# Four places of a three-part attention and mixing kernel: fillers at the front, the last division, whole value products, the last pair's transposes

## What was changed

At the front, six unused matmuls stand ahead of the first scores, and batch 0's value projection moves from segment 1 to segment 4 of the first step, with unused matmuls in its old place. The last group's quotient is taken from PSUM by VectorE (a reciprocal and a product) instead of a copy by ScalarE and a power and a product by GpSimd. In the pairs the value product is issued in one block, and the two heads of a row tile are transposed by one VectorE instruction. The last pair's probabilities are transposed by TensorE and kept by VectorE and ScalarE; its value product takes them from there. The reciprocals of the last three pairs go over VectorE, the last output products stand ahead of the mixing of batch 2, and that mixing is put among the work of batch 3.

```diff
...
@@ -518,7 +520,7 @@
                 t_order += [("A", b - 1)] if own and g == 3 and b > 0 else []
                 t_order += [("LN", b + 1)] if own and g == 2 and b + 1 < B else []
                 t_order += [("F", 0)] if s == STEPS - 1 else []
-            if i == 1:
+            if i == (1 if b else 4):
                 n_order += [("V", b)] if own and g == 0 else []
             if i == 2:
                 t_order += [("M", s - 1)] if 1 <= s <= STEPS else []
@@ -640,8 +642,32 @@
         b, p = divmod(n, PAIRS)
         return 2 * TILES * b + (TILES if p < PAIRS // 2 else 2 * TILES)
 
+    END = ALL - 3
+
     def r_bank(n):
-        return 6 if n < ALL - 3 else 7
+        return 6 if n < END else (7, 5, 2)[n - END]
+
+    def last_turned(which):
+
+        at = 2 * CAUSAL + QUADS * RUN + S * which
+        return flat[:, at:at + S]
+
+    def last_block(a, k):
+
+        bank, at = {0: (a, 0), 1: (2 + a, 0), 2: (4, 2 * P * a), 3: (2 + a, 3 * P)}[k]
+        return last_turned(bank)[:, at:at + S - P * k]
+
+    def wide_at(n):
+
+        at = 2 * CAUSAL + 3 * QUADS * RUN + S * (n - END)
+        return flat[:, at:at + S]
+
+    def recip_at(n):
+
+        if n < END:
+            return inv_chan
+        at = 2 * CAUSAL + 3 * QUADS * RUN + S * (3 + n - END)
+        return flat[:, at:at + S] if n < ALL - 1 else last_turned(5)
 
     def value_bank(v):
         return 7 if v % 2 else 5
@@ -778,7 +804,11 @@
 
             def turn_batch(b):
 
-                pe.wait_ge(c.oa_div, GROUPS * (b + 1))
+                if b < B - 1:
+                    pe.wait_ge(c.oa_div, GROUPS * (b + 1))
+                else:
+                    pe.wait_ge(c.oa_div, STEPS - 1)
+                    pe.wait_ge(c.t_free, t_done("O", LAST))
                 out = ps[:, t_bank(("A", b)), :] if b == B - 1 else t_slot("A", b)
                 for t in range(TILES):
                     mm = pe.transpose(out[:, t * P:(t + 1) * P], c.a_tok[:, t, :], c.ident[:])
@@ -809,9 +839,9 @@
                     mix[0].turn_input(pe, t_bank(("F", 0)))
 
                 segment(s, 1)
-                if g == 0:
+                if g == 0 and b > 0:
                     project_values(b)
-                if s == 1:
+                if s < 2:
                     keep_clock_with_weights(3)
                 if s >= 2:
                     times_values(s - 2, 1)
@@ -834,7 +864,9 @@
                 if g == 3 and b > 0:
                     output_product(b - 1)
                 if s == 0:
-                    keep_clock_with_weights(3)
+                    keep_clock_with_weights(2)
+                    project_values(b)
+                    keep_clock_with_weights(1)
 
                 segment(s, 5)
                 if s == 0:
@@ -880,12 +912,19 @@
 
                 if r_bank(n) == 6:
                     pe.wait_ge(c.ob_sb, n + 1)
+                elif n == END:
+                    pe.wait_ge(c.xt_ok, mix[6].k + 1)
+                elif n == END + 1:
+                    pe.wait_ge(c.end_dve, 2)
                 else:
-                    wait(pe, c.r_sb, n)
-                    pe.wait_ge(c.xt_ok, mix[6].k + 1)
-                pe.wait_ge(c.wide_ok, n + 1)
+                    pe.wait_ge(c.end_act, 2)
+                if n < END:
+                    pe.wait_ge(c.wide_ok, n + 1)
+                else:
+                    pe.wait_ge(c.end_wide, n - END + 1)
                 for t in range(TILES):
-                    mm = pe.transpose(ps[:, r_bank(n), t * P:(t + 1) * P], c.a_tok[:, t, :], c.ident[:])
+                    wide = c.a_tok[:, t, :] if n < END else wide_at(n)[:, t * P:(t + 1) * P]
+                    mm = pe.transpose(ps[:, r_bank(n), t * P:(t + 1) * P], wide, c.ident[:])
                 mm.then_inc(c.r_turned, 1)
 
             def times_values_b(n, kts):
@@ -894,10 +933,10 @@
                     pe.wait_ge(c.vb_ok, values_for(n))
                     if n == 0:
                         pe.wait_ge(c.n_free, n_done("W", B - 1))
-                    if n > 0 and r_bank(n - 1) == 6:
-                        pe.wait_ge(c.r_sb, n)
+                    if n > END:
+                        pe.wait_ge(c.o_normal, n)
                     else:
-                        wait(pe, c.ob_sb, n)
+                        wait(pe, c.r_sb, n)
                     pe.wait_ge(blocks_in(n), BLOCKS_IN * (n // 2 + 1))
                 for kt in kts:
                     for a in range(2):
@@ -1016,11 +1055,9 @@
                 if n == 0:
                     turn_batch(B - 1)
                 if n >= 3:
-                    times_values_b(n - 3, (0, 1))
+                    all_values(n - 3)
 
                 scores(n, 2)
-                if n >= 3:
-                    times_values_b(n - 3, (2, 3))
                 if p in VALUE_STEPS:
                     for v in (0, 1):
                         project_values_b(n, values_before(n) + v)
@@ -1059,6 +1096,7 @@
             pe.wait_ge(c.w_lo, 2)
             project_half(0, "KF", c.kf_ps)
             project_half(1, "QF", c.qf_ps)
+            keep_clock_with_weights(6)
             pe.wait_ge(c.woa_loaded, 16)
             pe.wait_ge(c.set_const, 10)
             pe.wait_ge(c.ident_high, 1)
@@ -1069,24 +1107,56 @@
             for n in range(ALL):
                 step_b(n)
 
-            all_values(ALL - 3)
-            output_product_b(ALL - 4)
-            turn_reciprocals(ALL - 3)
+            def turn_last(i, k, a):
+
+                bank, at = {0: (a, i * P), 1: (2 + a, (i - 1) * P), 2: (5, 2 * P * a + (i - 2) * P), 3: (2 + a, 3 * P)}[k]
+                return pe.transpose(ps[:, bank, at:at + P], p_rows(i)[:, a, k * P:(k + 1) * P], c.ident[:])
+
+            def last_values():
+                n = ALL - 1
+                pe.wait_ge(c.end_dve, 3)
+                pe.wait_ge(c.end_act, 2)
+                for kt in range(TILES):
+                    for a in range(2):
+                        h = (2 * n + a) % HEADS
+                        mm = pe.matmul(ps[HD_B * a:HD_B * (a + 1), 0, kt * P:S], c.v_b[:, kt, h * HD_B:(h + 1) * HD_B],
+                                       last_block(a, kt), start=(kt == 0), stop=(kt == TILES - 1))
+                mm.then_inc(c.ob_ps, 1)
+
+            all_values(END)
+            turn_reciprocals(END)
             pe.wait_ge(c.s_exp, UNITS_OF_PAIR * ALL - 2)
-            mix[6].keys(pe, 1)
-            mix[6].receptance(pe, 0)
-            all_values(ALL - 2)
-            turn_reciprocals(ALL - 2)
-            output_product_b(ALL - 3)
-            mix[6].values(pe, 1)
-            output_product_b(ALL - 2)
+            pe.wait_ge(c.gated_ok, mix[5].k + 1)
+            for a in range(2):
+                for i in range(3):
+                    turn_last(i, 0, a)
+                turn_last(2, 2, a)
+            pe.wait_ge(c.s_exp, UNITS_OF_PAIR * ALL)
+            turn_last(3, 0, 0).then_inc(c.end_turned, 1)
+            turn_last(3, 0, 1).then_inc(c.end_turned, 1)
+            turn_last(3, 2, 0)
+            turn_last(3, 2, 1).then_inc(c.end_turned, 1)
+            for a in range(2):
+                for i in range(1, TILES):
+                    turn_last(i, 1, a)
+                turn_last(3, 3, a).then_inc(c.end_turned, 1)
+            output_product_b(END - 1)
+            all_values(END + 1)
+            turn_reciprocals(END + 1)
             turn_reciprocals(ALL - 1)
-            all_values(ALL - 1)
+            last_values()
+            output_product_b(END)
+            output_product_b(END + 1)
             output_product_b(ALL - 1)
-            mix[7].turn_input(pe, 0)
-            mix[7].keys(pe, 1)
+            mix[6].keys(pe, 7)
+            mix[6].receptance(pe, 1)
+            mix[6].values(pe, 3)
+            mix[7].turn_input(pe, 6)
+            for _ in range(5):
+                pe.matmul(ps[:, 0, :], c.wb_hi[:, 0:P], c.xn_hi[:], start=True, stop=True)
+            mix[7].keys(pe, 5)
             mix[7].receptance(pe, 0)
-            mix[7].values(pe, 1)
+            mix[7].values(pe, 2)
 
         @block.vector
         def _(dve):
@@ -1099,6 +1169,20 @@
                     dve.tensor_reduce(c.neg_max[:, s % 2, j + a, qt:qt + 1], ps[:, n_bank(("N", s, i, a)), :], AX_X,
                                       ALU.max, negate=True).then_inc(c.n_free, 1)
 
+            def divide_last_group():
+
+                at = BLK * (LAST % GROUPS)
+                o = ps[:, t_bank(("O", LAST)), :].rearrange("p (t j d) -> p t j d", t=TILES, j=GROUP)
+                inv = c.o_tok[:, :, :, 0]
+                dve.wait_ge(c.t_ps, t_done("O", LAST))
+                dve.wait_ge(c.oa_div, LAST)
+                dve.reciprocal(inv, o[:, :, :, HD_A]).then_inc(c.last_inv, 1)
+                dve.wait_ge(c.last_inv, 1)
+                dve.tensor_tensor(c.a_tok[:, :, at:at + BLK].rearrange("p t (j d) -> p t j d", j=GROUP),
+                                  o[:, :, :, 0:HD_A],
+                                  inv.rearrange("p t (j a) -> p t j a", a=1)
```

(132 more changed lines are left out.)

## The program it belongs to

```python
x = x + attn_a(layernorm(x))   # 16 heads of 8 channels, no mask, softmax over 512 keys, then Wo
x = x + ffn(layernorm(x))      # xr, xk = x_prev + mu * (x - x_prev); sigmoid(xr Wr) * (relu(xk Wk)^2 Wv)
x = x + attn_b(layernorm(x))   # 16 heads of 64, causal; z = exp(s - max); z / (sum z + ghost) @ V, then Wo
x = x + ffn(layernorm(x))
```

## The kernel as it stood

| stretch, us | TensorE busy | VectorE busy | granted TensorE clock |
|---|---|---|---|
| 0 to 15 | 9.35 | 7.10 | 1.00 |
| 15 to 31 (first step) | 15.26 | 11.29 | 0.58 |
| 31 to 60 | 27.87 | 20.57 | 0.58 |
| 60 to 120 | 55.99 | 52.54 | 1.00 |
| 245 to 275 (change of attention) | 22.13 | 20.01 | 0.83 |
| 400 to 500 (pairs) | 97.48 | 95.55 | 1.00 |
| 573 to 590 (tail) | 12.17 | 4.64 | 0.90 |
| 590 to 613 (tail) | 10.82 | 8.96 | 0.82 |

### Its profile

The page is one execution under the profiler, slowest core; times in us unless marked ns, Lnnn a source line. Parts: engine busy times, 40 slices in busy tenths (PEclk is TensorE's granted clock), DMA queues, the critical chain, the costliest instruction groups (busy, mean ns, idle before and its releaser), DMA issues. The chain is left out here.

```text
span 613.4 us, 11456 instructions
## 1 busy us (share of the span) xinstructions
PE 555.3 (91%) x3517; PEld 311.3 (51%) x3517; DVE 510.0 (83%) x1343; ACT 393.0 (64%) x994; POOL 309.3 (50%) x328
## 2 busy tenths in 40 slices
PE   6999998999999998687999999999999999998773
PEld 5543333443433343354556566565665665655542
DVE  4667898888888864589999999999999999999523
ACT  2017877978878867446677666777576867757421
POOL 6031769528423754420675446665266834447450
PEclk9557999999999999888999999999999999999997
DMA  5740511511421000035756667576766666767720
GB/s 146 246 149 3 170 36 35 169 39 34 138 70 36 1 1 1 1 102 149 197 154 178 166 174 199 138 188 155 201 167 162 158 183 174 194 162 179 194 65 17
DMA packets 40701, 75.63 MB, mean 123 GB/s; under 512 B 10304, under 2 KB 16832, under 8 KB 40512
## 3 DMA queue, kind: packets, MB, share of 16 engines
q1 hardware_dynamic: 33728, 60.77, 37.7%
q10 hardware_dynamic: 6912, 14.13, 7.5%
HBM read 12.47 MB, written 7.86 MB: 33 GB/s over the span
## 5 line engine op out<-in xcount | busy, mean ns | idle before, releaser
L1099 DVE TENSOR_REDUCE neg_max<-ps 128x1 f32<-128x512 f32 x256 | 161.6, 684 | 29.0 <-PE ps L736 27.4
L1372 ACT ACTIVATE probs<-ps 128x512 f32<-128x512 f32 x256 | 138.7, 608 | 38.8 <-PE ps L743 38.5
L1441 ACT ACTIVATE probs<-ps,neg_max_b 128x128 f32<-128x128 f32 (+3 forms) x256 | 133.2, 532 | 28.3 <-DVE neg_max_b L1178 27.2
L1178 DVE CUSTOM_DVE_ANT_0 ps<-ps,causal_mask 128x128 f32<-128x128 f32 (+3 forms) x256 | 117.8, 502 | 9.6 <-PE ps L874 9.4
L1189 DVE STREAM_TRANSPOSE probs<-probs 128x128 f32<-128x128 f32 (+3 forms) x256 | 115.1, 487 | 6.9 <-ACT probs L1441 6.5
L874 PE MATMUL ps<-stack 64*128 64x128 f32 (+3 forms) x768 | 94.8, 353 | 7.1 <-ACT probs L1441 6.6
L736 PE MATMUL ps<-stack,q_stack 32*128 32x512 f32 x256 | 81.2, 533 | 11.3 <-DVE neg_max L1099 9.1
L874 PEld LDWEIGHTS ps<-stack 64*128 64x128 f32 x768 | 58.4, 188 | 56.0 <-ACT probs L1441 40.1
L743 PE MATMUL ps<-q_stack,stack 32*128 32x512 f32 x256 | 81.8, 507 | 0.8 <-DVE xn_lo L1121 0.8
L736 PEld LDWEIGHTS ps<-stack,q_stack 32*128 32x128 f32 x256 | 31.9, 195 | 86.0 <-DVE neg_max L1099 60.8
L766 PE MATMUL ps<-probs,v_a 128*32 128x512 f32 x512 | 69.9, 618 | 4.1 <-ACT probs L1372 2.9
(11 more groups left out here) (161 smaller groups left out, 932.7 us busy)
## 6 DMA issues: line engine op xcount, KB each, us to landing
probs<-probs SPq DMA_DIRECT2D x260, 104.0 KB, 2.6
q_stack<-probs SPq DMA_DIRECT2D x120, 104.0 KB, 2.6
probs<-probs ACTq DMA_DIRECT2D x92, 104.0 KB, 2.8
q_stack<-probs ACTq DMA_DIRECT2D x40, 104.0 KB, 2.8
stack<-rows_k SPq DMA_DIRECT2D x15, 256.0 KB, 2.7
q_stack<-rows_q SPq DMA_DIRECT2D x15, 256.0 KB, 3.0
rows_k<-stack SPq DMA_DIRECT2D x13, 256.0 KB, 3.0
rows_q<-stack SPq DMA_DIRECT2D x12, 256.0 KB, 3.3
```

The costliest lines, as they stand in the source:

```text
L1099: dve.tensor_reduce(c.neg_max[:, s % 2, j + a, qt:qt + 1], ps[:, n_bank(("N", s, i, a)), :], AX_X, ALU.max, negate=True).then_inc(c.n_free, 1)
L1178: dve.tensor_tensor_reduce(out=s, in0=s, in1=c.causal_mask[:, S - w:S], scale=-1.0, scalar=FLOAT_MAX, op0=ALU.add, op1=ALU.min, accum_out= ...
L1372: act.activation(probs(j + a, kt), ps[:, t_bank(("T", n, a)), :], ACT.Exp, scale=SCALE_A)\
L1441: act.activation(p_rows(i)[:, a, :], ps[:, 2 * (i % 2) + a, 0:w], ACT.Exp, scale=-1.0, bias=c.neg_max_b[:, h, i:i + 1], accum_out=c.sum_b[ ...
```

## Expected

Four places each had their own bound: TensorE's clock and gap, its quotient wait, VectorE's transposes, and TensorE's tail work. Gains of 7 + 4.5 + 4 + 6.5 = 22 us off 614.2 gave 592 us, range 583 to 603.

## On the chip

Run time went down by 3.9%.

The changed kernel took 590.74 us (median of four executions, 586.81 to 592.63) where the kernel before took 615.75 on the same occasions: a ratio of 0.9605, 95% interval 0.9511 to 0.9698. The execution profiled after the change took 586.81 us with a span of 585.0, the fastest of its four, so the difference of the two traces (28.4 us) is larger than that of the medians (25.0).

The account below looks back on a forecast made before the run.

Parts of the forecast that it names:

- the tail: After the last pair: no DMA exchange, TensorE's own work 16.6 us, batch 2's mixing hidden in batch 3's waits; 6.5 us less.
- the change of stage: Last group's quotient: division on VectorE removes nearly all of TensorE's 4.57 us wait; 4.5 us less.
- the front: First step onward: fillers close TensorE's 1.99 us gap, clock stays up, segments shorten; 8 us counted, less one, so 7.
- a renewed fall of the clock: In the second step: the clock falls again, taking one us off the 8 counted for the front.
- The pairs: Second attention's pairs: joined 256-wide transposes save VectorE 0.45 us a pair, of which 0.12 is counted; 4 us in all.
- The twenty transposes on TensorE: Tail: five groups of four transposes, part of TensorE's 16.6 us, priced with three turned reciprocals at 0.60 us.
- the missing exchange by DMA: Tail: last pair no longer exchanged through DMA, so TensorE's own work ends at about 590.5 us instead of 597.1.
- The way to slower that was feared: Pairs: one-block value products delay third scores 0.8 us in 32 pairs, 26 us; front's clock falls; 629 us; slower 0.04.

## Review

### Why the prediction was right in its sum and wrong in its shares

The prediction was 592 us, the kernel took 590.74, 25.0 us less than before. The main cause is the removal of waits and work at three places: the tail, from the last maximum to the end, is 9.7 us shorter (40.59 to 30.85 us), the first two pairs of the second attention 6.6 to 7.5 (26.42 to 18.94, in some executions 19.86), and the other 30 pairs 4.1 to 4.7 (296.27 to between 291.5 and 292.2 in all kernels with joined transposes). That is 20.4 to 21.9 us; before the change there is one trace, after it the figures agree in all traces in which the place was left alone. Of this, undoing one thing at a time brought back 5.5 us (the last division), 3.4 (the order of the tail), 3.2 (its reciprocals) and, as an estimate from sixteen pairs, 2.8 (the joined transposes). The rest, 3 to 4.6 us of the medians, lies in the first attention, where the clock of TensorE varies so much from execution to execution that these runs don't settle how much of it the changed front gives.

That the sum came within 1.3 us is in part luck: the tail gave 3.2 us more than was counted and the change of stage 2.1 to 3.0 more, and the first attention at most 4.6 of the 7 counted for the front.

The front (predicted 7 us) is the step that failed, and it failed by what it was read from. It took the low clock of the one profile before (0.58 from 15 to 60 us) for a property of the kernel. With both parts of the front undone, so that TensorE had the same instructions there as before, the clock fell at the same place, 17 us, but was back at 27 us and not at 55, and the fourth step began at 55.9 us instead of 63.4; that is the trace of the fastest of four executions, so the long fall may still come in others. This kernel took 593.96 us, 0.9705 of the time before, an interval of 0.9513 to 0.9896 that overlaps with that of the whole change (0.9511 to 0.9698); so a gain of 7 us by the front is not excluded, and none is not either. Undoing only the fillers gave 588.74 us, only the place of the value projection 589.58: no loss that can be measured. What these traces do show of the front is its first step: 18.7 us before, 12.6 with the change, 11.8 with the projection back in its old place, 14.6 without the fillers, 15.6 without both, so 3 us against the kernel with both undone.

Behind the first step most of that was lost again, where the prediction had counted one us for a renewed fall of the clock. The changed kernel and four variants that differ from it only behind the first attention were traced. In all five the clock fell within 31 to 38 us, for 3.4 to 20.5 us, then 141 to 142 us behind the start of the fourth step, for 6.8 to 10.2 us, and once more 34 to 41 us after that. The first pair of the second attention began at 243.7 us in the changed kernel's trace, at 249.7 to 251.7 in the other four, and at 250.2 before the change; with the fillers, the place of the projection or both undone it began at 244.3 to 244.7. So four of five traces with the new front were at most 0.5 us ahead of the one before when the second attention began. None of the other four traces has the fall at 141 us, so as far as nine traces tell it goes with the new front as a whole and is no chance of one execution; why it comes is open. The Trainium skill, page "TensorE: Matmul & The Clock Gate", section "Part 1: The HAM clock gate", says that the number of slow matmuls at a kernel's start differs from run to run and reckons the cost at under 1% of a usual span. It speaks of the start; the falls here come at 15.7 us or later, behind work at the full clock, and the spread of the five traces at the first pair, 8.0 us, is 1.4% of 590.

The change of stage (predicted 4.5 us) was right in its mechanism and too small. With the division back on ScalarE and GpSimd alone, TensorE waited 4.57 us again and the first pair took 15.5 us instead of 10.0: 5.5 us. What was left out is that the clock falls behind this wait: in both traces that have it the clock was low for 6.8 us behind it, and in none of the others did it fall in the first pair. The second pair was 1.25 us shorter as well (10.15 to 8.90), but that is not the division's: with the division back it took 8.89, and some 9.8 in the executions in which the clock fell there, as it did in the profile before.

The pairs (predicted 4 us) came out at 4.1 to 4.7, by two errors that cancel. One joined transpose of 256 elements was priced as half of a pair of two, 0.38 us; it takes 0.44. So four joined ones save VectorE 0.2 us a pair, not 0.45. But a larger part of that reaches the end than the 0.12 counted of 0.45: sixteen undisturbed pairs went from 159.77 to 157.48 us, 0.14 each, and with single transposes again they took 158.96, so the transposes are 0.09 of it; the other 0.05 was not taken apart. The Trainium skill, page "Vector Engine (DVE) Microarchitecture Reference", section "Measured stream behaviour on trn2", gives about 75 ns as the fixed cost of an instruction, measured on built-in operations with one and two sources; four instructions less would by that estimate save 0.30 us a pair. Measured were 0.18 to 0.2, so the measurement is below it.

The tail (predicted 6.5 us) was right in its mechanism and too small: from the last maximum to the last added output product it went from 24.3 to 15.7 us, 8.6 less, and behind that 1.1 less, where the clock had fallen for 6.8 us before and now falls only in the last 1.2. The twenty transposes on TensorE, counted at 3.0 us, took 2.35, and TensorE's work in all 14.8 instead of 16.6. The prediction told the gain as the missing exchange by DMA. With batch 2's mixing products put ahead of the last output products that stretch grew by 3.4 us, and with the reciprocals back on GpSimd by 3.2. If the two add up, which no run with both tried, they are 6.6 of the 8.6 us. That the remaining 2 us are the exchange is only argued: before, ScalarE spent 5.2 us on issuing its part of it ahead of a copy that TensorE and GpSimd needed. It was not tried alone, and it has a rival in the same trace: the clock was low from 580.8 to 584.3 us, and batch 2's keys and receptance took 1.60 and 1.92 us there, where they take 1.12 and 1.05 at the full clock.

The way to slower that was feared, the value product in one block holding back the third scores by 0.8 us in each pair, did not come: every pair but a few got shorter, and VectorE was still busy for 95.5 of 100 us.

### What to carry to other kernels

A stretch at the low clock in one trace isn't yet a cost of the kernel: look at the granted clock of several executions, or undo the part and see if it comes back, before it is priced. And look behind the place that was mended, since a gain at one place can be lost to a fall of the clock further on. Waits of one engine for another came back nearly unchanged and were the safer ground for a prediction: here the division (4.57 us of wait in both traces that have it) and the tail (30.83 to 30.85 us in the six kernels that left it alone). Here the clock fell behind the 4.57 us of wait both times, and without the wait that fall went too; by difference it was worth some 0.9 us of the 5.5.

### What was not expected of the hardware

With the same TensorE instructions up to there, the fourth step began at 55.9 us in one trace and at 63.4 in another. The stretch from the fourth step to the first pair took 186.8 to 193.9 us in the nine traces, and its length follows the time that TensorE spent at the lower level in it: 186.8 us with none, 188.4 with 3.4, 189.9 with 6.8, 190.9 with 10.2, 192.3 with 13.7 and 193.8 to 193.9 with 17.1, so 0.40 to 0.47 us for each us at half the clock. The front's fillers and the new place of the projection raised the clock in the first step, and all five traces with both had a fall 141 to 142 us behind the fourth step that no other trace has.
